# Gathers one by one and edge rows two tiles at a time, each behind a step of the other batch's products

**Trace summary.** One profiled execution on the slowest core, in us unless ns is written; L12 is line 12 of the kernel. 1 busy time (PEld: TensorE's weight loads), 2 busy tenths in 40 slices (PEclk: granted clock), 3 DMA queues, 4 the chain that ended last, 5 costly groups with the idle time before them and its releaser, 6 DMA issues.

```text
span 1024.9 us, 25250 instructions
## 1 busy us (share of the span) xinstructions
PE 879.6 (86%) x6156; PEld 479.3 (47%) x6157; DVE 872.1 (85%) x2328; ACT 450.8 (44%) x1689; POOL 439.3 (43%) x485
## 2 busy tenths in 40 slices
PE   2588887999348998989999998999989989998988
PEld 1344443444114564546556464545545454554546
DVE  6676777876439999998999999898998999899893
ACT  5788888633421442516143242613425251441523
POOL 1221111000165656655464666545465564546500
PEclk7799998999659989898988989898888989989897
DMA  9000000032488879777787888678687787869720
GB/s 171 1 0 1 0 0 1 1 131 112 161 259 264 300 263 329 269 253 254 248 308 248 318 300 287 228 254 280 228 323 245 260 286 262 295 227 320 239 57 11
DMA packets 59459, 204.85 MB, mean 200 GB/s; under 512 B 20117, under 2 KB 20181, under 8 KB 54909
## 3 DMA queue, kind: packets, MB, share of 16 engines
q0 software_dynamic: 27616, 109.14, 32.2%
q1 hardware_dynamic: 22504, 88.84, 24.9%
q10 hardware_dynamic: 9268, 6.19, 2.1%
HBM read 194.83 MB, written 9.30 MB: 199 GB/s over the span
## 4 chain that ended last, share of the span: by engine, by line
PE 42%; DVE 18%; issue 14%; DVEq 12%; ACT 6%; DMA 4%; POOL 2%; ACTq 1%; POOLq 0%; SPq 0%; another core or an unknown queue 0%
PE psum L1334 21%; PE psum L1315 11%; DVE q_mem L918 7%; PE psum L1349 6%; DVEq L910 5%; DMA x_mem<-h_rows,src_now 3%; DVE x_mem L753 3%; DVEq L913 3%; PE psum L1232 2%; DVEq L918 2%; ACT S L1144 2%; PE psum L1243 1%; POOL x_mem L530 1%; DVEq L339 1%; ACT hot_mem L1131 1%
## 5 line engine op out<-in xcount | busy, mean ns | idle before, releaser
L918 DVE TENSOR_TENSOR q_mem<-x_mem 128x448 f32 (+2 forms) x1296 | 676.2, 593 | 60.4 <-PE psum L1334 28.2
L530 POOL DMA_INDIRECT x_mem<-h_rows,src_now x323 | 384.7, 1191 | 260.1 <-issue 158.8
L1334 PE MATMUL psum<-q_mem,hot_mem 128*32 128x352 f32 x3230 | 368.8, 510 | 40.4 <-issue 16.9
L1144 ACT ACTIVATE S<-psum,laid 128x32 f32<-128x32 f32 (+1 forms) x799 | 149.2, 327 | 276.1 <-remote 167.9
L1334 PEld LDWEIGHTS psum<-q_mem,hot_mem 128*32 128x32 f32 x3230 | 134.4, 117 | 203.5 <-issue 153.2
L1315 PEld LDWEIGHTS psum<-S,place 128*128 128x128 f32 x1576 | 197.7, 203 | 48.0 <-issue 47.6
L1315 PE MATMUL psum<-S,place 128*128 128x32 f32 x1576 | 207.2, 286 | 14.3 <-issue 13.9
L1349 PE MATMUL psum<-dst_rel,iota_f 128*32 128x323 f32 x464 | 137.0, 438 | 0.0
L753 DVE TENSOR_SCALAR x_mem<-x_mem 128x320 bf16<-128x320 f16 x323 | 77.1, 295 | 42.4 <-issue 37.8
L1243 PE MATMUL psum<-x_mem,hot_mem 128*128 128x320 bf16 x323 | 69.1, 333 | 27.7 <-DVE x_mem L753 17.0
L1349 PEld LDWEIGHTS psum<-dst_rel,iota_f 128*32 128x32 f32 x464 | 52.0, 112 | 79.2 <-issue 76.0
(11 more groups left out here) (230 smaller groups left out, 466.0 us busy)
## 6 DMA issues: line engine op xcount, KB each, us to landing
x_mem<-in_edge_attr SPq DMA_DIRECT2D x60, 768.0 KB
x_mem<-in_edge_attr SPq DMA_DIRECT2D x35, 1024.0 KB
x_mem<-h_rows,src_now POOLq DMA_INDIRECT x323
out<-acc POOLq DMA_DIRECT2D x12, 256.0 KB
h_rows<-x_mem ACTq DMA_DIRECT2D x9, 320.0 KB, 2.5
x_mem<-in_x SPq DMA_DIRECT2D x1, 2304.0 KB
out<-x_mem ACTq DMA_DIRECT2D x9, 256.0 KB
x_mem<-in_L_gnn_W SPq DMA_DIRECT2D x1, 1024.0 KB, 12.5
```

Source lines behind the costliest of these rows:

```text
L530: pool.indirect_dma_start(x1[:, j * TB + t, :], None, h2_dram[:, :], bass.IndirectOffsetOnAxis(ap=now, axis=0)).then_inc(landed, 16)
L918: return nc.vector.tensor_tensor(q[s % RING_Q][:, 0:tiles, p % PG:p % PG + 1, :], x1_segs[:, first:first + tiles, ds(a, 1), :], x2_segs[:, ...
L1144: last = nc.scalar.activation(S[:, p * U:(p + 1) * U], sums, ACT.Copy, scale=coef[:, p:p + 1])
L1334: last = nc.tensor.matmul(ps[s % G][side * M:(side + 1) * M, 0:n * U], hot[:, j * TB + k, :], q[s % RING_Q][:, k, 0:n, :].rearrange("p n u ...
```

**Old kernel.**

| | us |
|---|---|
| median of 3 runs | 1029.2 (1026.99 to 1035.96) |
| profiled execution, its own time | 1026.74 |
| its span in the trace | 1024.9 |
| PE (TensorE) busy | 879.6 (86%) |
| DVE (VectorE) busy | 872.1 (85%) |
| POOL (GpSimd) busy | 439.3 (43%) |
| ACT (ScalarE) busy | 450.8 (44%) |
| L918, the products | 676.2 busy, 1296 instructions |
| L530, the gathers | 384.7 busy, 323 instructions |

**Reference program.**

```python
h = jnp.maximum(_layernorm(x, axis=-1), 0.0)
x = x + gcn(h, edge_index, W, b)                       # layer 0, with relu
h = jnp.maximum(_layernorm(x, axis=-1), 0.0)
x1 = h[src].reshape(-1, 16, 32)                        # layer 1
x2 = edge_attr_512.reshape(-1, 16, 32)
contrib = coeffs[None, :, None] * x1[:, i1, :] * x2[:, i2, :]
edge_out = zeros.at[:, i3, :].add(contrib)             # 64 paths (i1, i2, i3)
out = zeros.at[dst].add(edge_out.reshape(-1, 512))
x = x + out
```

**Change tried.** A block's products are cut into three steps: a new semaphore `marked` is raised after the 4th and the 8th product of each of the first four blocks, beside `multiplied` at the block's end. `wait_step` waits for a numbered step of the other batch, three to a block (0 is the start of that batch, 3 the end of its first block). The first four gathers of a batch are issued at once, and gather k from the fifth on waits for step k - 3, in place of the three stops after blocks 0, 1 and 2. Each of the four edge loads of a batch becomes two, of two tiles and of the one or two left, behind the steps 2 and 3, 5 and 6, 8 and 9, 11 and 12, where before they were behind 0, 3, 6 and 9. The number of DMAs for the edge rows doubles; the bytes stay.

```diff
-    STOPS = [0, TB // 4 + 1, TB // 2 + 1, 3 * TB // 4 + 1]
+    MARKS = [PG // 3, 2 * PG // 3]
+    STEPS = len(MARKS) + 1
+    MARKED = 2 * len(MARKS) * (G - 2)
+    AT_ONCE = 4
+    EDGE_STEPS = [[2, 3], [5, 6], [8, 9], [11, 12]]
...
+        def wait_step(eng, turn, j, step):
+
+            block, part = step // STEPS, step % STEPS
+            if part == 0:
+                eng.wait_ge(multiplied, group_before(turn, j * G + G - 1 + block))
+            else:
+                eng.wait_ge(marked, turn * MARKED + (j + 1) * (MARKED // 2) + block * len(MARKS) + part)
+
+        def halves(a, b):
+            return [(a, a + 2), (a + 2, b)]
...
                 for j in range(2):
                     at = tiles_before(CUT[j])
+                    wait_step(sp, turn, j, 0)
+                    if j:
+                        wait_rows(sp, x1_in[0], turn, TB)
+                        sp.sem_inc(sync_steps, 1)
                     for s in range(S4):
-
-                        sp.wait_ge(multiplied, group_before(turn, j * G + G - 1 + s))
-                        if j and s == 0:
-                            wait_rows(sp, x1_in[0], turn, TB)
                         if j == 0 and s == EARLY:
                             sp.wait_ge(agg_summed, C)
-                        a, b = CUT[j][s]
-                        to = x2_mem[:, (j * TB + at[s]) * D:(j * TB + at[s + 1]) * D]
-                        sp.dma_start(to, edge_full[s][:, ds(item, 1), a * D:b * D].rearrange("p b n -> p (b n)")
-                                     ).then_inc(x2_in[j], 16)
+                        first = j * TB + at[s] - CUT[j][s][0]
+                        for step, (a, b) in zip(EDGE_STEPS[s], halves(*CUT[j][s])):
+                            wait_step(sp, turn, j, step)
+                            to = x2_mem[:, (first + a) * D:(first + b) * D]
+                            sp.dma_start(to, edge_full[s][:, ds(item, 1), a * D:b * D].rearrange("p b n -> p (b n)")
+                                         ).then_inc(x2_in[j], 16)
...
                     for k in range(n):
-                        if k in STOPS:
-
-                            pool.wait_ge(multiplied, group_before(turn, j * G + G - 1 + STOPS.index(k)))
+                        if k >= AT_ONCE:
+                            wait_step(pool, turn, j, k - AT_ONCE + 1)
                             pool.sem_inc(pool_steps, 1)
                         gather(j, [k], landed[j][0 if k < n // 2 else 1])
...
+            dve.sem_inc(marked, MARKED)
...
                     last = product(s, first, tiles, p)
+                    if block < G - 2 and p % PG in MARKS:
+                        last.then_inc(marked, 1)
...
-                    dve.wait_ge(x2_in[j], turn * (16 * S4) + 16 * S4)
+                    dve.wait_ge(x2_in[j], turn * (32 * S4) + 32 * S4)
```

More of the change, by code:

```diff
@@ L311, in gnn_layers_kernel @@
         x2_last = [sem(f"x2_last{j}") for j in range(2)]
-        multiplied, summed = sem("multiplied"), sem("summed")
+        multiplied, summed, marked = sem("multiplied"), sem("summed"), sem("marked")
+        sync_steps = sem("sync_steps")
         hot_ready, saved = sem("hot_ready"), sem("saved")
@@ L425, in load_last @@
                     at = tiles_before(CUT_LAST[j])
+                    wait_step(sp, turn, j, 0)
+                    if j:
+                        wait_rows(sp, x1_last[0], again, tiles_before(CUT_LAST[0])[-1])
+                        sp.sem_inc(sync_steps, 1)
                     for s in range(S4):
[L427 to L435, removed]
+                        first = j * TB + at[s] - CUT_LAST[j][s][0]
+                        for step, (a, b) in zip(EDGE_STEPS[s], halves(*CUT_LAST[j][s])):
+                            wait_step(sp, turn, j, step)
+                            end = min(b, TR) if s == S4 - 1 else b
+                            if a < end:
+                                sp.dma_start(x2_mem[:, (first + a) * D:(first + end) * D], edge_last[s][:, a * D:end * D]).then_inc(x2_last[j], 16)
+                            if end < b:
+                                sp.dma_start(x2[0:TAIL, first + end, :], edge_tail).then_inc(x2_last[j], 16)
             sp.wait_ge(g_ready, 1)
@@ L961, in product_last @@
                     wait_rows(dve, x1_last[j], again, n)
-                    dve.wait_ge(x2_last[j], again * (16 * (S4 + j)) + 16 * (S4 + j))
+                    dve.wait_ge(x2_last[j], again * (32 * S4) + 32 * S4)
                     for g in range(G - 1):
```

**Forecast.** VectorE's products were taken to set the pace, 30.0 us a batch, unchanged; zero to a few us lost to late edge rows and a few regained from smoother traffic gave 1029 us, 8 in 10 between 1015 and 1045.

**After the run.** The kernel now needs 2.6% more time.

The changed kernel took 1057.99 us (median of 10 runs, 1045.24 to 1063.81), the kernel before 1027.76 us beside it: a ratio of 1.0256, 95% interval 1.020 to 1.0313. Some runs of either kernel fall into a slower state, and each ratio here is of the fast runs alone, so it differs a little from that of the medians. The profiled execution took 1058.65 us, its span is 1056.6 us, 31.7 us more than before. VectorE was busy as long as before (872.2 us against 872.1); TensorE was busy longer (903.1 against 879.6) with the same 6156 matmuls.

What follows compares the result with a forecast made beforehand.

Steps and rivals of the forecast that it cites:

- The gathers hardly move.: Next batch's gathers, issued by GpSimd 1.52 us apart at their own pace: only a few come 1 to 2 us earlier.
- the smoother traffic: Second-layer batches: smoother traffic lets TensorE's 26.6 us shrink, regaining a few us.
- No TensorE work, so nothing on that path gets shorter.: Half-item batches, 300 to 1010 us: the change removes no product, byte or TensorE work, so VectorE's path gets no shorter.
- the 26.6 us that VectorE waited for TensorE: VectorE's idle time in front of products behind TensorE, 420 to 960 us; smoother traffic might shrink it.
- the strongest way to the other side: Last edge piece lands after the batch's end; VectorE waits about 1 us in each of 24 batches, giving 1050 us.
- The sum that called the loading time enough: Batch of 14 tiles: 8.3 MB takes 22 us at 368 GB/s, 31 at about 270; 26 of 30 us needed, fits barely.
- The slower side: Whole kernel slower by over 1%, chance 0.25; strongest way was edge pieces landing late, 1050 us.
- rival in the list: Outcomes for the whole time: faster by over 1% 0.20, within 1% 0.55, slower by over 1% 0.25.

**Why the prediction was wrong.**

The prediction was no change, 1029 us, at most 1045; the time was 1058 us, a ratio of 1.0256 (1.020 to 1.0313).

**The main cause.** The second layer is worked off in batches of 14 and 13 tiles, and the gathers for the next batch run while VectorE multiplies the current one. The change releases the fifth and the sixth gather of a batch inside the current batch's first block in place of at its end, and the seventh, which stood behind them, follows sooner. The gathers then go out without a pause just when TensorE works on the 44 small matmuls at the start of a 14-tile batch, which bring two finished blocks of sums to their output rows. TensorE stands between these matmuls, its sums come late, and VectorE, which needs their buffers, stops. In the changed kernel these 44 matmuls took up to 11.48 us (7.06 at most before), and VectorE's waits on TensorE, with those whose release the profile doesn't name, went from 28.8 to 52.1 us. The kernel before with nothing changed but the fifth to the seventh gather let go at the batch's start was 4.2% slower (3.2 to 5.2). With all gathers step by step and the edge loads as before the kernel was 2.3% slower (1.6 to 2.9); with the fifth and the sixth held to the end of the block besides, it was 0.2% slower (-0.3 to 0.7), that is, unchanged.

**"The gathers hardly move."** This was read from a batch of 14 gathers, which in the kernel before go out without a pause in any case. In the batches of 13 gathers, which fall together with the 44 matmuls, the stop behind the first block did hold the fifth gather, by 1.6 to 5.3 us in eight of eleven. There the fifth to the seventh gather came 2.7 to 3.8 us earlier, counted from the batch's first product, where 1 to 2 were forecast. The step that failed is what that is worth. The earlier gathers were given no price, and the smoother traffic was to be a gain if anything. The prediction didn't ask what else ran in those microseconds. By the runs above, two of these gathers held back are the difference between 2.3% slower and unchanged. The stop behind the first block had kept the gathers out of TensorE's small matmuls.

**"No TensorE work, so nothing on that path gets shorter."** The change removes no TensorE work; that is true of the work and says nothing of its time: the same 6156 matmuls kept TensorE busy for 903.1 us in place of 879.6. The forecast took the 26.6 us that VectorE waited for TensorE between 420 and 960 us as a sum that could only stay or shrink. It was the sum that grew.

**The edge rows.** They did land late, as the strongest way to the other side had it (1050 us by about 1 us in each of 24 batches). The sum that called the loading time enough had put the need at 22 to 31 us and the time left at 26, so by its own slower rate it did not fit. But in the changed kernel VectorE waited for landed rows only 8.4 us, in three places. Late whole loads alone cost 0.66% (0.29 to 1.02), and with only the loads put back to their old steps and all else as changed the kernel still took 1060 us (1.028 times the kernel before). The slower side was right for a reason that was not the reason; it had the chance of 0.25, and no rival in the list named TensorE.

**What stays open.** With the gathers' old stops and the edge loads as changed, 1.3% remained (0.5 to 2.2). Halving alone measured 1.1% (0.0 to 2.1) and lateness alone 0.7%, too close to share it out; nor do these costs add to that of the gathers; that TensorE's lateness hides them is argued, not shown. Only 8.5 of the 29.0 us of added waits stand directly behind stalled matmuls, inside a batch; that the waits for TensorE in front of later batches are the same lateness carried along is argued as well.

Why a gather stalls TensorE is not shown. It isn't the bytes of the edge rows: with their loads cut to half the kernel still took 1057.74 us. The Trainium skill, "Runtime: NRT & Kernel Launch", section "Instruction fetch mechanics", says that an engine's sequencer fetches its instructions through a DMA queue of its own. A fetch held up behind the gathers would be one candidate, but the trace speaks against it: of the 51 gaps of over 0.3 us between small matmuls in the changed kernel's second layer, 3 have a packet of the traced instruction queue in them, and around the stall at 486 to 488 us it moved nothing between 479.6 and 501.7 us. Which engine that queue serves the trace doesn't say.

**What to carry to other kernels.**

A stop that looks like pure delay on an engine off the critical path may be what keeps its traffic out of another engine's dense stretch. Before moving a release earlier, list what the other engines do in the microseconds that it moves into, and look above all for long runs of small instructions there. Look at every kind of batch before calling a stop harmless: here it was idle in one kind and did its work in the other. And when two things are late at the same place, undoing the one that the profile names may give nothing: test each alone, and then the pair.

**What the runs showed of the hardware.**

- Indirect gathers in a row stall a run of small TensorE matmuls (32 columns, the address in a register) with gaps on "issue", most of 0.3 to 0.6 us. In the five kernels without a stop behind the fourth gather, 3 to 8 of the 11 runs of 44 took over 8 us, up to 12.6; in the six that kept one there, none did, and the best took 5.1 us.
- The kernel before has the stall too, in a place that the change didn't touch. Besides the runs of 44 it has 36 of 22 matmuls from 315 us on. Most of those took 2.64 us, but five took 5.4 to 7.5, with gaps in them, and all five ran beside a batch of 14 gathers, which go out without a pause there. In that trace all 29 gaps of over 0.3 us in such runs, and in the changed kernel's all 51, have a gather beside them. Two runs of 22 of the kernel before, the second as it begins, with its gaps, and one gather beside it:

```profile
730.88 2.64 PE L1315 MATMUL psum<-S,place 128*128 128x32 f32 x22
...
755.55 1.07 PE L1315 MATMUL psum<-S,place 128*128 128x32 f32 x6
756.97 0.40 PE L1315 MATMUL psum<-S,place 128*128 128x32 f32 x2 [0.35 <-issue]
757.70 0.28 PE L1315 MATMUL psum<-S,place 128*128 128x32 f32 x1 [0.33 <-issue]
...
757.83 1.21 POOL L530 DMA_INDIRECT x_mem<-h_rows,src_now  x1 [0.30 <-issue]
```

- A stalled run of matmuls pays again at the lower clock. With three gathers let go, in a run of 44 that such gaps held up from 487 to 491.5 us, the last 34 matmuls ran at a granted clock of 0.50 (1.2 GHz in place of 2.4) and took 7.27 us with no gap in them. The clock also falls to 0.50 behind a run of 44 that had no gap, so the fall itself isn't put down to the stall. From 310 us on the mean granted clock was 0.91 before and 0.88 with the change.
- The release of sums whose last matmul the profile ends at 484.42 us reached VectorE and ScalarE only at 491.19 and 490.71 us. Waits on "remote" on a single core can so be a TensorE that is held up: they went from 0.6 us to 11.8 with the change and to 25.8 with the three gathers alone.
